# A two-layer graph network: one picked step less in every second chunk of the first layer, and an earlier place for two edge copies in the second

### Which function is being tuned?

```python
def _L0_gnn_ref(h, theta_w, theta_b, phi_w, phi_b, src, dst):
    phi_all = h @ phi_w.T + phi_b
    diff = h[dst] - h[src]
    e = diff @ theta_w.T + theta_b + phi_all[src]
    out = jax.ops.segment_max(e, dst, num_segments=N_NODES)
    out = jnp.where(jnp.isneginf(out), 0.0, out)
    return out
def _L1_gnn_ref(node_feat, edge_feat, src, dst, eps):
    m = jax.nn.relu(node_feat[src] + edge_feat)
    neigh = jax.ops.segment_sum(m, dst, num_segments=N_NODES)
    return (1.0 + eps[0]) * node_feat + neigh
x = _layernorm(x + _L0_gnn_ref(x, ..., src, dst), axis=-1)
x = _layernorm(x + _L1_gnn_ref(x, edge_attr_48, src, dst, L1_gnn_eps), axis=-1)
```

### What does the change do?

In the first layer the chunks of slot 1 have 13 picked and 51 gathered steps; those of slot 0, and all of the second layer, stay at 14 and 50. A group may then hold one step. In the second layer ScalarE's order within a chunk was: widenings of this chunk's groups, the next chunk's groups 0 and 1, edge pieces 0 to 5, ReLU. It becomes: ..., next chunk's group 0, edge pieces 0 and 1, next chunk's group 1, edge pieces 2 to 5, ReLU.

```diff
+    PICKED_OF = [[PICKED, PICKED - 1], [PICKED, PICKED]]
     TAIL_PICKED = [PICKED, 8]
...
-        def picked_groups(layer, pair, slot):
+        def picked_steps(layer, pair, slot):
             j = tail_number(pair, slot)
             if j is not None:
-                return TAIL_GROUPS[j] if j < 2 else 0
-            return 0 if (layer, slot) == (0, 0) and isinstance(pair, int) and pair == 0 else GROUPS
+                return TAIL_PICKED[j] if j < 2 else 0
+            return 0 if (layer, slot) == (0, 0) and isinstance(pair, int) and pair == 0 else PICKED_OF[layer][slot]
+
+        def picked_groups(layer, pair, slot):
+            return -(-picked_steps(layer, pair, slot) // GROUP)
+
+        def group_size(layer, pair, slot, i):
+            return min(GROUP, picked_steps(layer, pair, slot) - GROUP * i)
...
-                        gather(layer, pair, slot, POOLED)
+                        gather(layer, pair, slot, T - picked_steps(layer, pair, slot))
...
-                for g in range(GROUP):
+                for g in range(n):
                     for j in J_ORDER:
...
             def chunk(layer, pair, slot, t0, n):
-                if picked_groups(layer, pair, slot):
-                    widen_chunk(layer, pair, slot)
+                widen_own(layer, pair, slot)
+                widen_next(layer, pair, slot, 0)
                 if layer == 1:
-                    move_edges(pair, slot, n)
+                    edges_here(pair, slot)
+                    move_edges(pair, slot, n, 0, 2)
+                widen_next(layer, pair, slot, 1)
+                if layer == 1:
+                    move_edges(pair, slot, n, 2, None)
                     relu(pair, slot, n)
```

More of the change, by code:

```diff
@@ L62, in gnn_resnorm @@
     POOLED = T - PICKED
+    PICKED_OF = [[PICKED, PICKED - 1], [PICKED, PICKED]]
     TAIL_PICKED = [PICKED, 8]
-    TAIL_GROUPS = [n // GROUP for n in TAIL_PICKED]
+    TAIL_GROUPS = [-(-n // GROUP) for n in TAIL_PICKED]
+    assert all(-(-n // GROUP) == GROUPS for of in PICKED_OF for n in of)
     KEY_ROWS = MAIN + 2
@@ L290, in rows_done @@
         def rows_done(layer, pair, slot):
-            rows_of = [POOLED, TAIL[1] - TAIL_PICKED[1]] + TAIL[2:]
+            rows_of = [TAIL[0] - TAIL_PICKED[0], TAIL[1] - TAIL_PICKED[1]] + TAIL[2:]
             all_tail = sum(rows_of[slot::2])
-            first = [T if (of, slot) == (0, 0) else POOLED for of in range(2)]
-            main = (PAIRS - 1) * POOLED
-            start = sum(first[of] + main + all_tail for of in range(layer)) + first[layer] - (0 if slot else FROM_X)
+            pooled = [T - PICKED_OF[of][slot] for of in range(2)]
+            first = [T if (of, slot) == (0, 0) else pooled[of] for of in range(2)]
+            main = [(PAIRS - 1) * pooled[of] for of in range(2)]
+            start = sum(first[of] + main[of] + all_tail for of in range(layer)) + first[layer] - (0 if slot else FROM_X)
             j = tail_number(pair, slot)
             if j is not None:
-                return 16 * (start + main + sum(rows_of[slot:j + 1:2]))
-            return pair * (16 * POOLED) + 16 * start
-        def picked_groups(layer, pair, slot):
+                return 16 * (start + main[layer] + sum(rows_of[slot:j + 1:2]))
+            return pair * (16 * pooled[layer]) + 16 * start
+        def picked_steps(layer, pair, slot):
             j = tail_number(pair, slot)
             if j is not None:
-                return TAIL_GROUPS[j] if j < 2 else 0
-            return 0 if (layer, slot) == (0, 0) and isinstance(pair, int) and pair == 0 else GROUPS
+                return TAIL_PICKED[j] if j < 2 else 0
[4 more added lines that the diff above has]
+            return min(GROUP, picked_steps(layer, pair, slot) - GROUP * i)
         def group_number(layer, pair, slot):
@@ L323, in pe_chunk, with picked_from @@
             return pair * 2 + (layer * LAYER_PICKED + slot - 1 + layer)
-        def picked_from(pair, slot):
-            return TAIL[1] - TAIL_PICKED[1] if tail_number(pair, slot) == 1 else POOLED
+        def picked_from(layer, pair, slot):
+            j = tail_number(pair, slot)
+            return (T if j is None else TAIL[j]) - picked_steps(layer, pair, slot)
         PIECES = T * D // BANK
@@ L400, in store_last, with load_srcs @@
                     store(slot, t0, n)
[L402 to L410, removed]
+            def load_srcs(layer, pair, slot):
+                n = picked_steps(layer, pair, slot) * P
+                start = (pair * 2 + slot + 1) * (PICKED * P) - n
+                sp.dma_start(srcs[:, slot, 0:n], key_all[:, bass.ds(start, n)]).then_inc(srcs_loaded[slot], 16)
             def load_edges(slot, t0):
@@ L427, in _ @@
             sp.wait_ge(key_stored, 32)
-            load_srcs(1, 1)
+            load_srcs(0, 0, 1)
             with sp.Fori(1, PAIRS) as pair:
@@ L434, in _ @@
                     load_idx(0, pair, slot, pair * (2 * T) + slot * T, T)
-                    load_srcs(slot, pair * 2 + slot)
+                    load_srcs(0, pair, slot)
                     store(slot, pair * (2 * T) + (slot - 2) * T, T)
@@ L440, in _ @@
                 if tail_number(pair, slot) < 2:
-                    load_srcs_tail(tail_number(pair, slot), slot)
+                    load_srcs(0, pair, slot)
                 store(slot, *chunks_end[tail_number(pair, slot)])
@@ L460, in _ @@
                 load_idx(1, 0, slot, slot * T, T)
-                load_srcs(slot, slot)
+                load_srcs(1, 0, slot)
             for g, (k0, n) in enumerate(zip(GROUP_AT, NODE_GROUPS)):
@@ L471, in _ @@
                     load_idx(1, pair, slot, pair * (2 * T) + slot * T, T)
-                    load_srcs(slot, pair * 2 + slot)
+                    load_srcs(1, pair, slot)
                     store(slot, pair * (2 * T) + (slot - 2) * T, T)
@@ L540, in _, with widen @@
                         table_first(0, part)
-            def widen(number, side, first=False):
+            def widen(number, ring, n, first=False):
                 act.wait_ge(node_hot, number + 1)
@@ L546, in widen, with widen_own, widen_next, edges_here @@
                     act.wait_ge(acc_ready, number - 1)
-                act.activation(node_wide[:, side, :, :, :], hot_node[:, side, :, :, :], ACT.Copy)\
+                act.activation(node_wide[:, ring, :, 0:n, :], hot_node[:, ring, :, 0:n, :], ACT.Copy)\
                    .then_inc(widened, 1)
[L550 to L556, removed]
+            def widen_own(layer, pair, slot):
+                for i in range(2, picked_groups(layer, pair, slot)):
+                    widen(group_number(layer, pair, slot) + i, side(layer, slot, i), group_size(layer, pair, slot, i))
+            def widen_next(layer, pair, slot, i):
+                if picked_groups(layer, pair, slot) and tail_number(pair, slot) != 1:
+                    n = picked_groups(layer, pair, slot)
+                    widen(group_number(layer, pair, slot) + n + i, side(layer, slot, n + i),
+                          group_size(layer, pair + slot, 1 - slot, i))
+            def edges_here(pair, slot):
                 j = tail_number(pair, slot)
@@ L565, in move_edges @@
                     act.wait_ge(normed, len(NODE_GROUPS))
-                for q, (a, b) in enumerate(pieces(n)):
+            def move_edges(pair, slot, n, q0, q1):
+                for q, (a, b) in list(enumerate(pieces(n)))[q0:q1]:
                     if not (isinstance(pair, int) and pair == 0 and slot == 0 and q < 2):
@@ L596, in _ @@
                 for i in range(2):
-                    widen(first + i, (first + i) % 2, first=layer == 0)
+                    widen(first + i, (first + i) % 2, GROUP, first=layer == 0)
                 for slot in range(2):
@@ L655, in _ @@
                         pool.wait_ge(q_made, Q_STEPS)
-                    gather(layer, 0, slot, T if (layer, slot) == (0, 0) else POOLED, first=layer == 0,
+                    gather(layer, 0, slot, T - picked_steps(layer, 0, slot), first=layer == 0,
                            t_first=FROM_X if (layer, slot) == (0, 0) else 0)
@@ L659, in _ @@
                     for slot in range(2):
-                        gather(layer, pair, slot, POOLED)
+                        gather(layer, pair, slot, T - picked_steps(layer, pair, slot))
                 for pair, slot, _, n in tail_chunks:
-                    gather(layer, pair, slot, n - (TAIL_PICKED + [0, 0])[tail_number(pair, slot)])
+                    gather(layer, pair, slot, n - picked_steps(layer, pair, slot))
                 for slot in range(2):
@@ L748, in count_batch, with pick_group @@
                 mm.then_inc(hot_used, 1)
-            def pick_group(number, ring, first=False):
+            def pick_group(number, ring, n, first=False):
                 pe.wait_ge(widened, number + 1)
@@ L766, in pick_chunk @@
                 for i in range(picked_groups(layer, pair, slot)):
```

(33 more changed lines are left out.)

### Where does the old version spend its time?

One profiled execution on the slowest core, in us unless ns is written; L12 is line 12 of the kernel. 1 busy time (PEld: TensorE's weight loads), 2 busy tenths in 40 slices (PEclk: granted clock), 3 DMA queues, 4 the chain that ended last, 5 costly groups with the idle time before them and its releaser, 6 DMA issues.

```text
span 3668.1 us, 44929 instructions
## 1 busy us (share of the span) xinstructions
PE 3163.2 (86%) x15907; PEld 2748.2 (75%) x15907; DVE 2708.6 (74%) x4897; ACT 1026.8 (28%) x590; POOL 2701.0 (74%) x2837
## 2 busy tenths in 40 slices
PE   6899999999999999991079999999999999999800
PEld 5788888888888888881068888888888888888700
DVE  6988989898988989893447676776767676766733
ACT  2222222222222222220123333333333333333200
POOL 7777777777777777765767777777777777777566
PEclk8999999999999999995589999999999999999955
DMA  3221212121121212121122323232322223231311
GB/s 97 44 65 42 65 42 65 42 65 42 42 65 42 65 42 65 42 55 43 38 57 60 100 60 99 60 99 60 96 62 71 87 59 99 60 99 42 80 38 43
DMA packets 122227, 229.16 MB, mean 62 GB/s; under 512 B 57052, under 2 KB 103441, under 8 KB 112578
## 3 DMA queue, kind: packets, MB, share of 16 engines
q0 software_dynamic: 90240, 69.48, 12.3%
q1 hardware_dynamic: 31746, 158.45, 11.9%
q10 hardware_dynamic: 190, 0.59, 0.1%
HBM read 139.23 MB, written 89.10 MB: 62 GB/s over the span
## 4 chain that ended last, share of the span: by engine, by line
PE 19%; DVE 17%; issue 8%; POOL 6%; ACT 3%; DMA 0%; DVEq 0%; POOLq 0%; ACTq 0%
PE ps_c L759 19%; DVE scan L1001 8%; POOL rows_sb L680 6%; DVE rows_sb L1025 3%; DVE rows_sb L1043 3%; ACT node_wide L547 2%; DVE gath L1084 1%; DVE ps_t L1020 1%; ACT ps_hist L569 1%; ACT ps_t L569 1%; POOL gath L611 0%; DVE mask L1034 0%; DVE gath L1050 0%; DVE spread L1224 0%; DMA rows_sb<-scan_rows,end_sb 0%
## 5 line engine op out<-in xcount | busy, mean ns | idle before, releaser
L759 PE MATMUL ps_c<-table,node_wide 128*128 128x480 f32 x14040 | 3040.5, 376 | 243.2 <-issue 159.5
L759 PEld LDWEIGHTS ps_c<-table,node_wide 128*128 128x128 f32 x14040 | 2607.4, 188 | 628.9 <-issue 165.1
L611 POOL DMA_INDIRECT gath<-x_rows,idx x1303 | 1229.8, 944 | 435.8 <-issue 395.2
L611 POOL DMA_INDIRECT gath<-c_rows,idx x1285 | 1217.8, 948 | 427.9 <-issue 390.6
L547 ACT ACTIVATE node_wide<-rows_sb 128x2560 fp32r<-128x2560 bf16 x351 | 823.2, 2346 | 2204.7 <-DVE rows_sb L1025 2204.7
L1043 DVE TENSOR_TENSOR rows_sb<-ps_c,mask 128x960 f32<-128x960 f32 x351 | 404.2, 1152 | 607.4 <-PE ps_c L759 588.4
L1001 DVE TENSOR_TENSOR_SCAN scan<-ps_t,scan,gath 128x64 f32<-128x64 f32 (+1 forms) x2496 | 610.2, 327 | 3.1 <-ACT gath L573 1.8
L1025 DVE TENSOR_TENSOR rows_sb<-ps_t,threshold 128x2560 bf16<-128x2560 int16 x351 | 523.3, 1491 | 12.2
L1050 DVE TENSOR_REDUCE gath<-rows_sb 128x96 f32<-128x960 f32 x351 | 404.7, 1153 | 12.2
L680 POOL DMA_INDIRECT rows_sb<-scan_rows,end_sb x196 | 210.8, 1076 | 62.0 <-issue 59.1
L955 DVE TENSOR_TENSOR hot_both<-ps_t,dst_lo 128x1024 bf16<-128x1024 f32 x208 | 251.8, 1211 | 1.7 <-PE ps_hist L746 1.7
(11 more groups left out here) (121 smaller groups left out, 404.1 us busy)
## 6 DMA issues: line engine op xcount, KB each, us to landing
scan_rows<-scan SPq DMA_DIRECT2D x50, 1536.0 KB
spread<-edge_attr SPq DMA_DIRECT2D x24, 1536.0 KB
srcs<-src_key SPq DMA_DIRECT2D x49, 448.0 KB, 4.3
gath<-x_rows,idx POOLq DMA_INDIRECT x1303
gath<-c_rows,idx POOLq DMA_INDIRECT x1285
rows_sb<-scan_rows,end_sb POOLq DMA_INDIRECT x196, 2.4
scan_rows<-scan SPq DMA_DIRECT2D x2, 888.0 KB
idx<-src SPq DMA_DIRECT2D x50, 32.0 KB
```

Of the source, the lines that this page charges most:

```text
L611: pool.indirect_dma_start(gath[:, slot, t * D:(t + 1) * D], None, table, bass.IndirectOffsetOnAxis(ap=idx[:, slot, t:t + 1], axis=0),).the ...
L759: mm = pe.matmul(made if R_OF[j] < R else acc[ring][:, g, :], node_wide[:, ring, j, g, :], table[:, part, j * W_ROW:j * W_ROW + R_OF[j] * ...
```

### What were the times without the change?

| | |
|---|---|
| median of 3 executions | 3668.69 us (3667.53 to 3672.01) |
| profiled execution | 3669.95 us, its span 3668.1 us |
| TensorE matmul busy | 3163.2 us (86%) |
| VectorE busy | 2708.6 us (74%) |
| GpSimd busy | 2701.0 us (74%) |
| ScalarE busy | 1026.8 us (28%) |
| 2588 gathers (L611), mean busy and issue gap | 0.95 us + 0.30 us |

### What did the forecast say?

The prediction took TensorE to bound the first layer before the change and GpSimd after it, with GpSimd's gathers capping the second layer. Gains of 18 and 27 us sum to 45 us: 3624 us, range 3610 to 3643.

### What happened to the run time?

The edit hardly moved the run time (-0.49%).

The changed kernel takes 3653.7 us (median of 5, 3650.32 to 3655.14), the kernel before beside it 3672.01 us: a ratio of 0.9951, 95% interval 0.9936 to 0.9965. That is 18 us less, where 45 were forecast, and outside the forecast range.

The account below looks back on a forecast made before the run.

Parts of the forecast that it names:

- TensorE bounds the first layer, 63.6 us a chunk; twelve chunks lose 4.29 us each.: First layer: TensorE, busy 317.69 of 318.00 us, is the bound; one picked step less in twelve chunks saves 51.5 us.
- GpSimd becomes the bound, the last chunk's scan begins some 17 us earlier, 18 us gained.: End of first layer: twelve extra gathers cost GpSimd 15 us, it becomes the bound, and the tail follows: 18 us gained.
- In the second layer two additions fit into VectorE's wait for ScalarE: 1.3 us less per chunk; GpSimd's 62.4 us caps it; 27 us.: Second layer: two 0.65 us additions fit VectorE's 2.76 us wait; chunks take 61.9 us, GpSimd caps the gain at 27 us.
- a lead of 34.6 us: Second layer's last 64-step chunk: GpSimd's gathers end at 3416.9, VectorE arrives at 3451.51; said to nearly cover the 31 us gain.
- the 4 that the forecast took off for it: Second layer: 31 us over 24 chunks, counted as 27 us because GpSimd's lead only nearly covers the gain.
- The strongest rival named: First layer pays 15 us of gathers as VectorE waits for them, second gains nothing: 3684 us; slower overall had chance 0.03.

### Why was the prediction half right?

The forecast was 45 us less, 18 from the first layer and 27 from the second. Measured were 18 us less.

**The main cause.** In the first layer the change takes 12 picked steps, 51 us of work, from TensorE, and the layer still gets 9.6 us longer, because VectorE cannot follow the shortened group, and because the waits that this makes lower TensorE's clock. TensorE's last group of a slot-1 chunk now lasts 4.49 us instead of 8.74. In that time VectorE has to put away the group before, make a one-hot matrix and prepare two edge-counting batches, for which it needs 8 us. TensorE waits 1.43 us and 1.36 us for the two batches, and after that its granted clock is 0.95 over 28 us, so that the next 120 matmuls take 27.2 or 28.1 us instead of 25.7. From the start of the last group to the start of those 120 matmuls TensorE took 9.44 us before (660.63 to 670.07) and takes 8.63 now (663.16 to 671.79; 8.78 in the next pair, 790.59 to 799.37): of the 4.25 us saved, the waits and the split counting matmuls leave 0.8 or 0.7. Then the clock takes 1.5 or 2.4 us. Behind the 120 some 0.4 us come back, as a wait of 0.16 us for a counting batch is gone (from their end to the next group 0.62 us before, 0.25 now). The sum is 0.3 or 1.4 us more for a pair of chunks, and that is what the index loads show: 127.1 us before (562.96 and 690.10), now 127.4 and 128.5 in turn (628.96, 756.38 and 884.91). With one counting batch moved ahead of the short group, and nothing else, the kernel took 3629.7 us instead of 3653.7.

**"TensorE bounds the first layer, 63.6 us a chunk; twelve chunks lose 4.29 us each."** Right: a single step took 4.49 us where two took 8.74.

**"GpSimd becomes the bound, the last chunk's scan begins some 17 us earlier, 18 us gained."** This step failed: the scan began 9.4 us later (1636.83 against 1627.48 us), and the first layer lost 9.6 us. The step weighed TensorE's work against GpSimd's and left out VectorE, which was busy for 280 of 318 us. Its slack was not where the work was cut. With the 51st step of eleven chunks neither gathered nor picked the time stayed at 3654.26 us, and GpSimd stood idle for 24.99 us at the end instead of 11.23: it did not bind. The step comes nearly true once the counting batch is out of the way. Then VectorE's scans wait for gathers (2.98 us in the middle of the layer), the last chunk's scan begins at 1612.14 us against 1627.48 before, and the first layer is worth 15.3 us (3644.96 us with the second layer's part alone, 3629.7 with both and the batch moved).

**The clock did not figure in the forecast at all.** The idle time alone would have left a gain of about 1.2 us per pair (0.8 at the short group and 0.4 behind the 120 matmuls). The run that filled it tells the two apart: with 14 useless matmuls, 3.0 us of work, ahead of each one-step group, TensorE had no gap, its clock stayed at 1.00, and the kernel took 3629.25 us, 24 us less with more work done. A pair took 125.9 us, 1.3 less than before. Filling a gap gives no time back by itself, so those 24 us, 2 us a pair, are what the lower clock took, but for 0.1 to 0.3 us a pair around the counting matmuls. The kernel with one batch moved says the same from the other side: TensorE was idle for 7.9 of 318 us, nearly the 8.4 of the whole change, but at a clock of 1.00, and the time was 24 us shorter.

**"In the second layer two additions fit into VectorE's wait for ScalarE: 1.3 us less per chunk; GpSimd's 62.4 us cap it; 27 us."** Right in mechanism and size. The second layer's part alone gained 27.9 us (3644.96 against 3672.86). VectorE's wait for a copy fell from 2.76 to 1.57 us, two chunks took 123.7 us instead of 126.4 at first, and from about 2770 us on 124.9, when VectorE waited up to 2.3 us for gathers. The cap set in halfway through the layer, though, and not near its end, as a lead of 34.6 us read at the last chunk suggests; 24 chunks at 1.36 us would be 33 us, so it cost about 5, and the 4 that the forecast took off for it had no working behind them. That they came close is in part luck.

**The strongest rival named** was that VectorE waits for late gathers at the head of its queue and the pickings restart late, 3684 us. Its shape, TensorE restarting late behind VectorE, is the one that came; its releaser was wrong. It was not gathers but VectorE's own counting operands that came late, and it came at the short group, not at the scan.

### What carries over to other kernels?

When work is taken from the engine that bounds a loop, look at the place in the loop where it is taken, not at the averages: list what the feeding engine must do while that one piece runs, and compare with the piece's new length. Here 8 us of VectorE work stood against 4.49 us of TensorE work, in an engine that was idle 12% of the time on average. Cut where the feeder has slack, or move the feeder's side work away from the cut.

When a tensor-bound loop gets small gaps, look at the granted clock behind them before pricing them at their length. If it falls, a run with filler matmuls of the gap's length shows how much of the loss is clock.

### What did the runs show of the hardware that was not expected?

Two waits of 1.43 and 1.36 us, with 0.65 us of counting matmuls between them, were enough for the granted clock to fall in a stretch in which TensorE had been busy without a break for over 50 us, and the fall cost 1.5 or 2.4 us, against 2.8 for the waits themselves. A single wait of 0.98 us in the kernel with the batch moved was followed by 80 matmuls at full clock (17.26 us), and the second layer's waits of at most 1.1 us, a few to a chunk and some 10 us apart, left the granted clock at 1.00 before and after the change. The Trainium skill, "TensorE: Matmul & The Clock Gate", section "HAM oscillation — how this bites in real kernels", tells of a kernel in which each tile's wait sent the clock down anew, so that the price was paid once per tile; here it is paid once per pair of chunks, in all the pairs looked at. Whether it is the length of the two waits, their closeness or the short counting matmuls between them that counts, no run here separates. Pairs that pay 2.4 us have the lower clock for longer (over 6 us against less than 4) and earlier, from within the second wait on; why they alternate with the others was not tried.
